# The border of a Mamba2 half and a routed attention half: first weights earlier and in quarters, a shorter top-k search, both rank rows loaded at once, finer waits

## The chip, the cores and the metric

The kernel runs on one core of a Trainium2 chip. The metric is the device time of one execution in microseconds (us); less is better. The core has five engines that run their own instruction streams and meet at semaphores: TensorE (PE, matmuls; PEld is its weight load), VectorE (DVE), ScalarE (ACT), GpSimd (POOL) and SyncE (SP, which here only issues DMAs).

## What is computed

The output is x + mamba(xn) + ffn(xn), with xn the layernorm of x (8 sequences, 1024 tokens, 512 columns, fp32). Cut to what matters:

```python
def _mamba2_block(x, ...):                    # the first half
    zxbcdt = layernorm(x) @ in_proj_w.T       # z 1024, xBC 1280, dt 16 columns
    xBC = silu(causal_conv4(xBC) + conv_b)    # xs, B, C
    ...                                       # 16 heads of 64, state 128
    y = (scan(xs, B, C, dt, A) + D * xs) * silu(z)
    y = y * rsqrt(mean(y * y, -1) + EPS) * gamma
    return x + y @ out_proj_w.T

def _L0_ffn_ref(x, w_qr, w_kvr, w_q, w_kv, w_out, null_kv, null_token):   # the second half
    q_top, q_idx = top_k(einsum('bnd,gd->bgn', x, w_qr), 512)    # 8 sequences, 4 groups
    kv_top, kv_idx = top_k(einsum('bnd,gd->bgn', x, w_kvr), 256)
    q = einsum('bgnd,ged->bgne', x[q_idx], w_q)
    k, v = split(einsum('bgnd,ged->bgne', x[kv_idx], w_kv))      # 8 heads of 64
    v = v * sigmoid(kv_top); k, v = with one null key and value ahead
    o = softmax(q k^T / 8) v  @  w_out * sigmoid(q_top)
    return where(counts > 0, scatter_add(o, q_idx) / counts, null_token)
```

## The kernel before

**Two halves.** The first half walks through 16 blocks of 512 tokens; a block is 4 chunks of 128, so there are 64 chunks. A chunk's chain is: `intra` on PE (32 matmuls `pair<-xdt,de`, line 1313), which needs `xdt` (DVE, line 1639); `y2` (DVE, 1691) adds its result to `yb`; `yz` (1697) multiplies by silu(z); ACT squares; `mean` (DVE, 1701); `root` on POOL; ACT writes the high half; `y_low` (DVE, 1705) the low half of the fp16 pair; then `gate` (PE, 1275) transposes it and `proj` multiplies it by the output weights. Other DVE steps of a chunk are `mask` (1682, 128x2048), `dxs` (1648), `y_in` (1664), `state_out`, `gram_out` and twice `z_silu` (1657).

The second half has 32 items, 4 groups of 8 sequences. An item loads its row of ranks onto all partitions (`rank_load`, SP, line 2412, into `rbc`: first the queries' row, then the keys'), counts them against token numbers with 6 DVE instructions (`rank`, 1802), makes slots (1812), gathers 6 times 128 rows (POOL, 2278), transposes them on PE (`row`, 1347), and then come `q` (PE, 1360), `q_low` (DVE, 1827), `k`, `v`, `max`, `score`, `value`, `oturn` and `out`. 

**The border.** In the last block the 64 rows of router logits (8 sequences, 4 groups, q and kv) are turned (`rank_in`), and the k-th largest value of each is searched bit by bit. A `bit` step is four DVE instructions in a chain: the candidate (1750, xor), the count over 64x1024 (1752), the comparison (1754) and the predicated copy (1756). The steps `ranks` 0 to 6 (1763 to 1777) then make every token's rank in its row, with a memset, an equality, two scans of 2.3 us, three other passes and a cast to fp16. The ranks go to DRAM (`rank_store`, SP, 2400); PE's `slots` (1338) and DVE's `taken` (1783 to 1795) make the table of scores from the same data, which `table_store` writes to DRAM (SP, 2404). The scores' table is needed late: POOL gathers `qsc` from it and the end of an item uses that.

**Weights.** A group has 16 weight slices of 128 columns (4 each for q, k, v and the output), 256 KB each in fp32. A slice is loaded by SP (`weight_in`, 2389), ACT writes the high fp16 half and scales the slice in place (`weight_high`), POOL subtracts (`weight_low`, 2271). All 16 slices of group 0 wait until the last `z` of the first half is done, since their place `w{hi,lo}0` is the place of the Mamba weights; they go through four buffers, two `wst` and two in `xq`. `row_out` writes into `xq`, so it waits for all 16, and so does `q`.

**What sets the order.** `Order` is a planner: each step has an engine, a cost in us and its needs, and is started by a simulated clock, the step that is due first ahead of others. PE's order is a given line; due times of the others follow from it backwards. `bit` and `ranks` are only put into gaps of DVE. The engines' streams are then fixed in this order, and SP's queue also carries the first half's loads (`de<-cum`). At the border, `mamba_done` and `attention` are waits of each engine: PE, DVE, POOL and SP wait there for the table's store (`tab_out`), ACT too, and ACT makes both `keys_id` there.

```python
            def mamba_done():                       # PE, and the like on DVE, ACT, POOL, SP
                q.wait_ge(S.o, NCH)
                q.wait_ge(S.tab_out, 16)
                q.wait_ge(S.rank_out, 16)
```

## Time and profile before

| what | value |
|---|---|
| median of 3 executions | 3883.81 us (3880.89 to 3884.11) |
| profiled execution, device time | 3891.22 us |
| its span in the trace | 3889.9 us |
| its mean granted TensorE clock | 0.968 |
| PE busy | 3607.6 us (93%), 28354 matmuls |
| DVE busy | 2963.8 us (76%) |
| ACT busy | 2544.6 us (65%) |
| POOL busy | 1842.5 us (47%) |
| PE's share of the chain that ended last | 35% (DVE 7%) |

The sum of busy times says that PE is nearly full over the whole; the page's 40 slices of 97 us each show where it is not. PE's row is `4899999999999999999747999999999999999998`, in tenths: it is full but for the first two slices and the three in the middle, 7, 4 and 7, and in the same place the row of the granted clock is `8899999999999999999868999999999999999999`. These three slices are the border, from about 1850 to 2140 us.

### The profile page before, as it was taken

The page shows a single profiled execution, that of the slowest core. Times are in us where ns is not written, and L with a number is a line of the kernel's source. Part 1 is how long each engine was busy: PE and PEld are TensorE (multiplying, and loading weights), DVE is VectorE, ACT ScalarE, POOL GpSimd, SP SyncE. Part 2 cuts the span into 40 slices and gives each one's busy share as a digit, 9 for nine tenths or more (in the row PEclk, how much of TensorE's full clock was granted, in tenths as well). Part 3 has the DMA queues.
Part 4 walks back from the last instruction along what each step waited for, and adds up shares of the span by engine and source line. Part 5 has one row for each costly group of instructions (what it writes and reads, how often), then busy time and mean ns, then how long its engine had stood idle before and what let it go on. Part 6 is the DMA issues. An engine that isn't in the chain of part 4 may idle for free. (4 is left out here: it accounts for less than half of the span.)

```text
span 3889.9 us, 72448 instructions
## 1 busy us (share of the span) xinstructions
PE 3607.6 (93%) x28354; PEld 2160.1 (56%) x28354; DVE 2963.8 (76%) x5374; ACT 2544.6 (65%) x4781; POOL 1842.5 (47%) x1483
## 2 busy tenths in 40 slices
PE   4899999999999999999747999999999999999998
PEld 2455555555555555555424665655666556666655
DVE  3788897878889787888948767777777776777664
ACT  4677777776777777676435666666666766666665
POOL 0233332323333232322337778766655755665565
PEclk8899999999999999999868999999999999999999
DMA  4232233233332233332254334444433533343333
GB/s 122 71 78 66 75 77 73 75 77 85 66 82 77 66 76 79 83 68 51 41 82 121 64 70 70 79 92 86 80 74 69 108 78 68 71 79 74 70 63 42
DMA packets 297669, 294.28 MB, mean 76 GB/s; under 512 B 38663, under 2 KB 223623, under 8 KB 295280
## 3 DMA queue, kind: packets, MB, share of 16 engines
q1 hardware_dynamic: 241008, 186.70, 19.3%
q0 software_dynamic: 56320, 102.94, 15.3%
q8 instruction: 225, 3.69, 0.4%
q14 instruction: 116, 0.95, 0.1%
HBM read 176.19 MB, written 101.71 MB: 71 GB/s over the span
## 5 line engine op out<-in xcount | busy, mean ns | idle before, releaser
L1613 DVE SCALAR_TENSOR_TENSOR cv<-raw,taps,cv 128x512 f32<-128x512 f32 x480 | 427.4, 900 | 69.6 <-ACT cv L2021 66.3
L2305 POOL TENSOR_TENSOR ph<-pf,ph 128x512 f16<-128x512 f32 x256 | 364.4, 1424 | 197.0 <-ACT ph L2164 195.1
L1863 DVE TENSOR_REDUCE smx<-pair 128x2 f32<-128x514 f32 x512 | 349.5, 685 | 98.5 <-PE pair L1401 95.5
L1220 PE MATMUL pair<-xhT,whi 128*128 128x512 f16 x1280 | 383.1, 381 | 0.2
L1896 DVE TENSOR_TENSOR ph<-pf,ph 128x512 f16<-128x512 f32 x256 | 261.7, 1022 | 98.0 <-ACT ph L2164 97.7
L1266 PE MATMUL pair<-whi,xhT 128*128 128x512 f16 x1024 | 325.7, 379 | 0.2 <-DVE gmask L1652 0.2
L1468 PE MATMUL pair<-whi,oT 128*128 128x512 f16 x1024 | 324.8, 379 | 0.5 <-DVE snl L1864 0.2
L1303 PE MATMUL pair<-ohi,yT 128*128 128x512 f16 x1024 | 318.8, 383 | 1.2 <-ACT yT L2078 1.2
L1360 PE MATMUL pair<-xq,whi 128*128 128x512 f16 x1024 | 309.5, 384 | 4.8 <-ACT kb L2093 3.0
L2051 ACT ACTIVATE de<-de,cum 128x128 f32<-128x128 f32 x1024 | 310.1, 392 | 1.0
L2158 ACT ACTIVATE pf<-pair 128x1024 f32<-128x1024 f32 x256 | 262.4, 1025 | 37.1 <-PE pair L1430 31.9
L2310 POOL TENSOR_TENSOR ohl<-of,ohl 128x256 f16<-128x256 f32 x256 | 216.8, 849 | 127.1 <-ACT ohl L2169 124.3
L2164 ACT CAST ph<-pf 128x1024 f16<-128x1024 f32 x256 | 268.7, 1050 | 4.9
L2299 POOL DMA_INDIRECT y<-res,slot_i x128 | 205.7, 1607 | 138.0 <-ACT res L2182 122.2
L1313 PEld LDWEIGHTS pair<-xdt,de 128*128 128x128 f32 x2048 | 243.9, 196 | 13.9 <-issue 7.2
L2278 POOL DMA_INDIRECT gat<-rows,slot_i x192 | 196.8, 1025 | 114.5 <-DVE slot_i L1812 79.9
L1313 PE MATMUL pair<-xdt,de 128*128 128x64 f32 x2048 | 243.1, 278 | 6.5 <-DVE xdt L1639 6.5
L1827 DVE SCALAR_TENSOR_TENSOR qa<-pair,qa 64x512 f16<-64x512 f32 x256 | 176.6, 690 | 93.9 <-ACT qa L2130 90.1
L1220 PE MATMUL pair<-xhT,wlo 128*128 128x512 f16 x640 | 243.3, 380 | 0.0
L1448 PE MATMUL pair<-vhi,ph 128*128 128x65 f16 x2048 | 240.7, 195 | 0.0
L1450 PE MATMUL pair<-vhi,ph 128*128 128x65 f16 x2048 | 240.6, 194 | 0.0
L1449 PE MATMUL pair<-vlo,ph 128*128 128x64 f16 x2048 | 240.1, 193 | 0.0
(248 smaller groups left out, 10170.6 us busy)
## 6 DMA issues: line engine op xcount, KB each, us to landing
de<-cum SPq DMA_DIRECT2D x64, 1024.0 KB, 9.4
...
```

The costliest lines, as they stand in the source:

```text
L1220: ins = pe.matmul(bk[:], w[:, k, ws], xt[:, ha, k, :], start=n == 0, stop=n == 3 * KD - 1)
L1266: pe.matmul(pz[:], xt[:, ha, k, cs], w[:, k, j * 512:(j + 1) * 512], start=n == 0, stop=False)
L1303: ins = pe.matmul(bk[:], yT[:, ha * KI + k, :], w[:, k, :], start=k == 0 and n == 0, stop=k == KI - 1 and n == 2)
L1313: ins = pe.matmul(pw[:, h * HD:(h + 1) * HD], de[ch % 2][:, h, :], xdt[:, h, :], start=True, stop=True)
L1360: ins = pe.matmul(bk[:], w[:, k, ws], xq[:, ha * KD + k, :], start=n_ == 0, stop=n_ == 3 * KD - 1)
L1468: ins = pe.matmul(bk[:], o_[:, ha * KD + k, :], w[:, k, 3 * D:4 * D], start=k == 0 and m == 0, stop=k == KD - 1 and m == 2)
L1613: ve.scalar_tensor_tensor(c_[:], r_[:, t:t + BLK], taps[:, ct, t:t + 1], c_[:], ALU.mult, ALU.add).then_inc(done, 1)
L1863: ve.tensor_reduce(smx[:, qt, 2 * h2:2 * h2 + 2], sc[:, :, 0:NK + 1], AX.X, ALU.max)
L2051: ins = ac.activation(d_[:, h, :], d_[:, h, :], ACT.Relu, bias=cum_t[i % 2][:, c, h:h + 1], scale=-1.0)
L2158: ac.activation(f[:].rearrange("p k q -> p (k q)"), bank("score", n, h)[:], ACT.Exp, scale=SCALE).then_inc(S.pf, 1)
L2164: ac.copy(p_[:, 0], f[:]).then_inc(S.ph, 1)
L2305: po.tensor_tensor(p_[:, 1, 1], f[:, 1], p_[:, 0, 1], ALU.subtract).then_inc(S.plp, 1)
```

## The change

1. **Weights of group 0.** 12 of the 16 slices, those of q, k and v, belong to the first half's end; the last 4, of the output, are loaded in the second half by the items' planner. Slices 0 to 7 wait only for the last convolution, 8 to 15 for the last `z`. For this the Mamba weights are cut in two pairs of tiles, `whi/wlo` (convolved columns) and `zhi/zlo`, and group 0's are four pairs `wq`, `wk`, `wv`, `wo`; the setup's five pieces have 512, 512, 432, 432 and 448 columns in place of 464 each. All slices go through the two `wst` buffers.
2. **The bits.** The candidate is kept as it is to be tried next, so that a step is three DVE instructions (1759, 1765, 1768), with no xor of its own.
3. **The ranks.** The stored row is min(count of equals so far, places left for them) + count of greater so far. It is ready after step 4 of the seven (`RANKED`), without the cast; steps 5 and 6 make what `slots` reads. The memset is a step by itself, `ranks_zero`, and may run earlier. `rank_in` stands earlier in PE's line.
4. **The rank rows.** Both rows of item 0 are loaded at once: the second goes into the place of `ka[0]` (`rbc_k0`).
5. **Waits.** `tab_out` is waited for by ACT's `oturn_out` alone (and by POOL's `qsc`, as before). PE has neither `mamba_done` nor `attention`. `q`, `k`, `v` and `out` each wait for their quarter of the weights, `q` only for four of the six rows. `keys_id(1)` is made after item 0's `v_out`.

The planner gets new costs and needs for these, and moves instructions around the border. The diff, cut to its core:

```diff
+FIRST_SLICES = 12
+CUTS = (0, 512, 1024, 1456, 1888, WC + NH)
-RANKS = (1.4, 0.8, 2.3, 1.3, 1.3, 2.3, 1.1)
+RANKS = (0.75, 2.3, 1.3, 2.5, 1.3, 1.3, 1.3)
+RANKED = 4
...
-        add("DVE", 1.9, ("bit", bit), [("bit", bit + 1) if bit < 31 else ("rank_get", 1)])
+        add("DVE", 1.7, ("bit", bit), [("bit", bit + 1) if bit < 31 else ("rank_get", 1)])
+    add("DVE", 0.9, ("ranks_zero", 0), [("inter", CK * blk - 1)])
...
-    add("SP", 0.5, ("rank_store",), [("ranks", len(RANKS) - 1)], extra=5.0)
+    add("SP", 0.5, ("rank_store",), [("ranks", RANKED)], extra=3.5)
...
-    for k in range(NSP):
-        add("SP", 0.5, ("weight_in", 0, k), [("z", NCH - 1, 1)] + ([("weight_low", 0, k - 4)] if k > 3 else []), extra=9.0)
+    for k in range(FIRST_SLICES):
+        free = ("conv", blk, CONVS[-1]) if k < NSP // 2 else ("z", NCH - 1, 1)
+        add("SP", 0.5, ("weight_in", 0, k), [free] + ([("weight_low", 0, k - 2)] if k > 1 else []), extra=5.0)
...
-        add("SP", 0.5, ("rank_load", 0, kind), [("set_early",), ("rank", 0, QT - 1) if kind else ("rank_store",)], extra=3.0)
+        add("SP", 0.5, ("rank_load", 0, kind), [("set_early",), ("rank_store",)], extra=3.5)
...
-        add("ACT", 0.6, ("row_out", 0, j), [("row", 0, j), ("weight_low", 0, NSP - 1)])
+        add("ACT", 0.6, ("row_out", 0, j), [("row", 0, j), ("z", NCH - 1, 1)])
...
-            whi = sb(mam, "whi", [P, KD, WC], F16)
-            wlo = sb(mam, "wlo", [P, KD, WC], F16)
+            whi, wlo = (sb(mam, f"w{h}", [P, KD, CH], F16) for h in ("hi", "lo"))
+            zhi, zlo = (sb(mam, f"z{h}", [P, KD, DI], F16) for h in ("hi", "lo"))
...
-        wts = [[sb(ctx, f"w{h}0", [P, KD, NW], F16) for h in ("hi", "lo")]]
+        first_w = [[sb(ctx, f"w{s}{h}0", [P, KD, D], F16) for h in ("hi", "lo")] for s in "qk"]
         wst = sb2(ctx, "wst", [P, KD, SC], F32)
-        wts.append([sb(ctx, "whi1", [P, KD, NW], F16)])
+        first_w += [[sb(ctx, f"w{s}{h}0", [P, KD, D], F16) for h in ("hi", "lo")] for s in "vo"]
...
+        rbc_k0 = ka[0][:].rearrange("p h k -> p (h k)")[:, 0:L]
...
@@ PE, qs
-                q.wait_ge(S.xr, RT * (n + 1))
-                q.wait_ge(S.wlo, NSP * (g + 1))
+                q.wait_ge(S.xr, RT * n + QT)
+                q.wait_ge(S.wlo, NSP * g + NSP // 4)
...
@@ DVE, bit (n is 31 to 0)
-                if n < 31:
-                    ve.tensor_scalar(cand, found, 1 << n, None, ALU.bitwise_xor).then_inc(*own.up())
-                    q.wait_ge(*own.now())
                 ve.tensor_scalar(junk, lg, cand.bitcast(F32), 0.0, ALU.is_ge, ALU.add, accum_out=num[:, 1:2]).then_inc(*own.up())
...
-                ve.copy_predicated(found, ok, cand).then_inc(*own.up())
+                flip = 1 << 30 if n == 31 else 3 << n - 1 if n else 1
+                ve.scalar_tensor_tensor(cand, cand, flip, ok, ALU.bitwise_xor, ALU.bitwise_xor).then_inc(*own.up())
...
@@ DVE, ranks
+                    ve.tensor_tensor_scan(rk, gt, zero, 0.0, ALU.add, ALU.add).then_inc(*own.up())
                 elif k == 4:
+                    ve.scalar_tensor_tensor(rk16, re, num[:, 2:3], rk, ALU.min, ALU.add).then_inc(S.topk, 1)
                 elif k == 5:
+                    ve.scalar_tensor_tensor(eq, re, num[:, 2:3], eq, ALU.is_le, ALU.mult).then_inc(*own.up())
                 else:
+                    ve.tensor_tensor(gt, gt, eq, ALU.add).then_inc(S.topk, 1)
...
@@ ACT, row
-                q.wait_ge(S.wlo, NSP)
+                q.wait_ge(S.z_mm, 2 * NCH)
...
@@ ACT, oturn_out
+                q.wait_ge(S.tab_out, 16)
...
@@ SP, weight_in
-                q.wait_ge(S.z_mm, 2 * NCH)
+                q.wait_ge(S.conv_mm, NCT * NBLK)
+                if k >= NSP // 2:
+                    q.wait_ge(S.z_mm, 2 * NCH)
...
@@ SP, rank_load
-                q.wait_ge(S.ranked, RT * n + QT * kind)
-                sp.dma_start(rbc[:], rank_d[b * 2 * G + kind * G + g].partition_broadcast(P)).then_inc(S.rbc[kind], 16)
+                if n:
+                    q.wait_ge(S.ranked, RT * n + QT * kind)
+                sp.dma_start(rbc_k0 if n == 0 and kind else rbc[:], rank_d[b * 2 * G + kind * G + g].partition_broadcast(P)).then_inc(S.rbc[kind], 16)
```

What the planner makes of it is seen in three places. A row gives the line, the operation and its tiles. First **DVE, the last chunk of the first half**, from `xdt` (`xdt<-pair,dt`) through `y2` (`yb<-yb,pair`) to the counts of item 0 (`rjunk,slot_f<-rbc,cst`). Before:

```order
L1639 TENSOR_TENSOR xdt<-pair,dt 128x1024
...
L1691 TENSOR_TENSOR yb<-yb,pair 128x1024
L1763 MEMSET xsT 64x1024
L1764 TENSOR_SCALAR xsT,num<-xin,key 64x1024
L1697 SCALAR_TENSOR_TENSOR yb<-yb,zs 128x1024
...
L1705 SCALAR_TENSOR_TENSOR yhl<-yb,yn,yhl 128x1024
L1775 SCALAR_TENSOR_TENSOR xsT<-xsT 64x1024
L1777 CAST xsT<-xsT 64x1024
L1783 TENSOR_REDUCE xn<-pair 128x64
...
L1802 TENSOR_SCALAR rjunk,slot_f<-rbc,cst 128x640 x4
L1802 TENSOR_SCALAR rjunk,slot_f<-rbc,cst 128x896 x2
```

Now:

```order
L1780 SCALAR_TENSOR_TENSOR xin<-xsT 64x1024
L1665 TENSOR_TENSOR gmask<-pair,cst 128x128
L1782 TENSOR_SCALAR xsT,num<-xin,key 64x1024
L1695 TENSOR_TENSOR de<-de,gmask 128x2048
L1784 TENSOR_TENSOR num<-cst,num 64x1
L1785 SCALAR_TENSOR_TENSOR xsT<-xsT 64x1024
L1652 TENSOR_TENSOR xdt<-pair,dt 128x1024
...
L1704 TENSOR_TENSOR yb<-yb,pair 128x1024
L1710 SCALAR_TENSOR_TENSOR yb<-yb,zs 128x1024
L1714 TENSOR_SCALAR yn<-yn 128x1
L1817 TENSOR_SCALAR rjunk,slot_f<-rbc,cst 128x640
L1718 SCALAR_TENSOR_TENSOR yhl<-yb,yn,yhl 128x1024
```

All the ranks' passes now stand ahead of the last `y2` (four of them ahead of the last `xdt`), where all of them stood behind it, and the first count of item 0 stands ahead of the last `y_low`.

Second, **SP's queue at the border**, from the store of the ranks on (`wst<-wo` and `xq<-wo` are weight slices of the output, `scores<-xn` is the table's store, `null_bc` a row of constants). Before, and then now:

```order
L2389 DMA wst<-wo 128x4x128
L2400 DMA rank<-xsT 64x1024
L2389 DMA wst<-wo 128x4x128
L2389 DMA xq<-wo 128x4x128
L2412 DMA rbc<-rank 128x1024
L2404 DMA scores<-xn 128x64x4
L2412 DMA rbc<-rank 128x1024
L2381 DMA null_bc<-null_tok 128x512
```

```order
L2408 DMA wst<-wkv 128x4x128 x4
L2419 DMA rank<-xsT 64x1024
L2432 DMA rbc<-rank 128x1024
L2432 DMA ka<-rank 128x1024
L2423 DMA scores<-xn 128x64x4
L2398 DMA null_bc<-null_tok 128x512
L2432 DMA rbc<-rank 128x1024
L2408 DMA wst<-wo 128x4x128
```

The store of the ranks and both rows of item 0 are now next to one another, with no weight slice between them, and the table's store stands ahead of the row of item 1 and of all four slices of the output.

Third, **POOL from the last chunk's root on** (`yn<-yn,neghalf`). Before, and then now:

```order
L2271 TENSOR_TENSOR wlo<-wst,whi 128x4x128 x2
L2271 TENSOR_TENSOR wlo<-xq,whi 128x4x128
L2238 TENSOR_TENSOR yn<-yn,neghalf 128x1
L2271 TENSOR_TENSOR wlo<-xq,whi 128x4x128
...
L2271 TENSOR_TENSOR wlo<-wst,whi 128x4x128 x2
L2271 TENSOR_TENSOR wlo<-xq,whi 128x4x128
L2278 DMA gat<-rows,slot_i 128x520 x6
```

```order
L2289 TENSOR_TENSOR wvlo<-wst,wvhi 128x4x128 x2
L2263 DMA y<-ob 128x512
L2258 TENSOR_TENSOR yn<-yn,neghalf 128x1
L2296 DMA gat<-rows,slot_i 128x520 x6
L2263 DMA y<-ob 128x512
L2280 MEMSET pnm 128x384
L2281 MEMSET vhi 128x1040
L2302 DMA qsc<-scores,slot_i 128x4 x2
L2289 TENSOR_TENSOR wolo<-wst,wohi 128x4x128
```

Between the root and the gathers stand no weight slices any more; the first slice of the output stands behind two gathers from the scores' table.

## Rows read from the trace of the kernel before

**Rows 1.** Busy time by stretch: us, busy (instructions) of each engine, PE clock, DMA share, GB/s.
```profile
1985.00:2025.00 40.00, 6.33 (x49) 4.75 (x50) 8.86 (x25) 11.68 (x16) 12.56 (x13) 0.54 0.90 114
2025.00:2066.00 41.00, 30.33 (x152) 14.25 (x150) 35.13 (x84) 18.29 (x32) 22.19 (x22) 0.79 0.44 117
...
2076.00:2110.00 34.00, 30.91 (x242) 17.63 (x242) 30.06 (x52) 24.26 (x37) 29.32 (x25) 1.00 0.54 135
```

**Rows 2.** Timeline of PE: start us, us, line, operation, [idle before <-releaser].
```profile
1858.15 3.68 PE L1313 MATMUL pair<-xdt,de 128*128 128x64 f32 x32
...
1909.70 1.89 PE L1275 MATMUL pair<-id,yhl 128*128 128x128 f16 x16 [8.49 <-DVE yhl L1705]
...
1949.40 7.06 PE L1313 MATMUL pair<-xdt,de 128*128 128x64 f32 x32 [6.13 <-DVE xdt L1639]
1973.37 1.89 PE L1275 MATMUL pair<-id,yhl 128*128 128x128 f16 x16 [16.92 <-DVE yhl L1705]
...
1984.29 0.71 PE L1338 MATMUL pair<-cst,xsT 64*128 64x64 f32 x8
2014.06 1.03 PE L1347 MATMUL pair<-id,gat 128*128 128x128 f16 x8 [29.06 <-DMA gat<-rows,slot_i]
...
2024.76 0.58 PE L1360 MATMUL pair<-xq,whi 128*128 128x512 f16 x1 [3.02 <-ACT kb L2093]
...
2076.23 0.60 PE L1360 MATMUL pair<-xq,whi 128*128 128x512 f16 x2 [1.77 <-ACT xk L2122]
```

**Rows 3.** Timeline of DVE, the last four chunks of the first half.
```profile
1863.81 1.22 DVE L1691 TENSOR_TENSOR yb<-yb,pair 128x1024 f32<-128x1024 f32 x1
...
1868.09 2.27 DVE L1682 TENSOR_TENSOR de<-de,gmask 128x2048 f32<-128x2048 f32 x1
...
1893.14 1.22 DVE L1691 TENSOR_TENSOR yb<-yb,pair 128x1024 f32<-128x1024 f32 x1 [0.72 <-PE pair L1313]
...
1923.97 1.22 DVE L1691 TENSOR_TENSOR yb<-yb,pair 128x1024 f32<-128x1024 f32 x1 [0.60 <-PE pair L1313]
...
1949.18 0.14 DVE L1750 TENSOR_SCALAR key<-key 64x1 int32<-64x1 int32 x1
...
1951.09 0.14 DVE L1750 TENSOR_SCALAR key<-key 64x1 int32<-64x1 int32 x1
...
1956.49 1.22 DVE L1691 TENSOR_TENSOR yb<-yb,pair 128x1024 f32<-128x1024 f32 x1 [3.52 <-PE pair L1313]
...
1961.78 2.28 DVE L1769 TENSOR_TENSOR_SCAN xsT<-xsT 64x1024 f32<-64x1024 f32 x1
```

**Rows 4.** Timeline of SP's queue at the border.
```profile
1984.72 0.52 SPq L2400 DMA_DIRECT2D rank<-xsT  x1
...
1987.98 0.34 SPq L2412 DMA_DIRECT2D rbc<-rank  x1
1988.37 0.43 SPq L2404 DMA_DIRECT2D scores<-xn  x1
1998.39 3.93 SPq L2412 DMA_DIRECT2D rbc<-rank  x1
```

**Rows 5.** DMA issues of 1940 to 2070: KB each, median us from issue to landing.
```profile
scores<-xn SPq DMA_DIRECT2D x1, 128.0 KB, 17.2
```

**Rows 6.** Timeline of DVE at the start of the second half.
```profile
1994.71 0.88 DVE L1802 TENSOR_SCALAR_CACHE_REDUCE rjunk<-rbc,cst 128x640 f16<-128x640 f16 x1 [7.46 <-DMA rbc<-rank]
...
2007.76 1.15 DVE L1802 TENSOR_SCALAR_CACHE_REDUCE rjunk<-rbc,cst 128x896 f16<-128x896 f16 x1 [9.40 <-DMA rbc<-rank]
...
2031.14 1.39 DVE L1827 SCALAR_TENSOR_TENSOR qa<-pair,qa 64x512 f16<-64x512 f32 x2 [4.02 <-ACT qa L2130]
```

**Rows 7.** Timeline of POOL under the ranks' operations of DVE.
```profile
1964.98 4.22 POOL L2271 TENSOR_TENSOR wlo<-wst,whi 128x512 f16<-128x512 f32 x2
```

**Rows 8.** All of POOL's weight slices: ns min/median/max, first and last start.
```profile
L2271 POOL TENSOR_TENSOR wlo<-wst,whi x56: 1145/1160/2130, 1940.9 to 3115.8; 128x512 f16<-128x512 f32 x56
```

More of the change, by code:

```diff
@@ L428, in arrange @@
     alone.run()
-    order = Order(plan, first, [t for step, t in alone.at.items() if alone.nodes[step][0] == "DVE"], ("bit", "ranks"))
+    order = Order(plan, first, [t for step, t in alone.at.items() if alone.nodes[step][0] == "DVE"], ("bit", "ranks", "ranks_zero"))
     arrange_steps(order, line, True)
@@ L620, in arrange_items @@
         elif name in "qkv":
-            after = each("row_out", n, RT) + [("weight_low", n // NB, NSP - 1)]
+            after = each("row_out", n, QT if name == "q" else RT) + [("weight_low", n // NB, NSP // 4 * ("qkv".index(name) + 1) - 1)]
         elif name == "max":
@@ L662, in arrange_items @@
         for e in range(KT):
-            add("ACT", 1.2, ("k_out", n, e), [("k", n, e), two])
+            add("ACT", 1.2, ("k_out", n, e), [("k", n, e), two] + ([("keys_id", 1)] if n == 1 else []))
             add("DVE", 1.4, ("k_low", n, e), [("k_out", n, e)])
@@ L667, in arrange_items @@
         add("SP", 0.5, ("keys", n), each("k_out", n, KT) + [two], extra=4.0)
+        if n == 1:
+            add("ACT", 1.9, ("keys_id", n), [("max", 0, 0)])
         if n % NB < 2:
-            add("DVE", 1.2, ("keys_null", n), [("nulls", n // NB), ("max", n - 2, QT * H // 2 - 1)])
+            add("DVE", 1.2, ("keys_null", n), [("nulls", n // NB), ("max", n - 2, QT * H // 2 - 1)] + ([("keys_id", 1)] if n == 1 else []))
         for k in range(QT * H // 2):
@@ L1733, in nulls @@
                 ins.then_inc(S.nv, 1)
-            found, cand, ok = (key[:, j:j + 1] for j in range(3))
+            cand, ok = (key[:, j:j + 1] for j in range(2))
             ks = cst[0:NR, C_K:C_K + 1]
```

151 lines of the change are left out of this document (76 added, 75 removed).

## The prediction

> **What bounds the kernel now.** Start with the page's 40 slices: PE is at 9 tenths in 35 of them, so a change at the border can only give back what PE loses there. The second view is the table of stretches [rows 1]: from 1985 to 2025 PE is busy for 6.33 of 40.00 us while no engine passes 12.56 us; only the DMA engines are busy (share 0.90). From 2025 to 2066 PE has 30.33 of 41.00 us at a granted clock of 0.79, and from 2076 on it is full at clock 1.00. The third view is PE's timeline [rows 2], with the idle time ahead of each group and what ended it: 16.92 us ahead of the last `gate` (until DVE's `yhl`), 29.06 us ahead of the first `row` (until a gather), 3.02 us ahead of `q`. So the border is a chain through one engine after another, and the sum below is that chain. DVE's timeline [rows 3, 6] and SP's [rows 4] give its links.
>
> I count from T, the start of `y2` of chunk 62, 1923.97 [rows 3], and give places after it as +.
>
> **1. Up to T.** The step `nulls` no longer stands ahead of `y2` of chunk 60: its intra ends at 1858.15 + 3.68 = 1861.83 [rows 2], `y2` starts at 1863.81 [rows 3], so 2.0 us go. The other moves around chunk 60 cancel within 1 us by the same durations, and I take nothing. In chunk 61 `y_low` no longer stands behind `mask` (2.27 [rows 3]): gate 61 came 1909.70 - 1893.14 = 16.56 after `y2`, and the chain of 1.2 us passes, a root and a 1.7 us bit gives 12.2. From there DVE's own work up to the next `y2` sets the pace; by the rows' durations it ends at 27.9 in place of 1923.97 - 1893.14 = 30.83. A bit is 1951.09 - 1949.18 = 1.91 us with the xor of 0.14 in it [rows 3], so about 1.7. **-2.9**, and with the nulls **-4.9**. The setup's other cuts carry the same columns: 0, within 0.5 either way.
>
> **2. From `y2` of chunk 62 to that of 63.** It took 1956.49 - 1923.97 = 32.52 [rows 3]. Now ranks 0 to 3 (0.7, a scan of 2.28 [rows 3], 1.2, a scan and a small one 2.4) stand ahead of the last `xdt`; intra of 7.06 us [rows 2] starts when that is done. Adding DVE's work gives `xdt` done at +30.5 and `y2` at +37.6: **+5.1**. The stored row of ranks is ready at +32.5, under that intra.
>
> **3. From `y2` to the last `gate`.** It took 1973.37 - 1956.49 = 16.88 [rows 2, 3], with all the ranks' passes in DVE's way and weight slices in POOL's: two of them took 4.22 us [rows 7] where a slice alone takes 1.16 [rows 8], and the root stood behind them. Without either it is `y2` 1.2, `yz` 1.2, square 1.2, mean 0.2, root 0.8, high 1.15 and low 1.4, which makes 7.1: **-9.8**. One count of item 0 stands ahead of `y_low`. Its row was stored at +32.5; store 1987.98 - 1984.72 = 3.26 [rows 4], load 3.3 (as the store) to 1994.71 - 1987.98 = 6.73 [rows 4, 6], thus +39 to +42.5, and `y_low` is due at +43.4: hidden, by 1 us at the least. Gate to the end of `slots` stays: 1984.29 + 0.71 - 1973.37 = 11.63 [rows 2], so +56.3.
>
> **4. From the end of `slots` to `q`.** It took 2024.76 - 1985.00 = 39.76 [rows 2]: two weight loads ahead of the row's load, a wait of 7.46, the queries' counts, a wait of 9.40 for the second row [rows 6], gathers, rows and `keys_id`. Both rows are there now before the last `gate`. The six counts (0.88 to 1.15 [rows 6]) are done at +50, ahead of `slots`' end, gathers land from +54 to +60, and what stays is the rows of PE, 1.9 us of one `keys_id` and four of the `row_out`: `q` at +62.8, **6.5** us behind `slots`. **-33.3**. PE's waits for the table's store and for the sixteenth slice, which stood here, cover nothing else: by the new order the slices of q, k and v are through POOL before `slots` ends.
>
> So far -4.9 + 5.1 - 9.8 - 33.3 = **-42.9**; `q` of item 0 at 1981.9.
>
> **5. What is late next: the table's store.** It moves 128 KB in 17.2 us [rows 5], since its pieces are 16 bytes. Before, everybody waited for it anyway. Now SP issues it at about +58.6, and behind it on the same queue the row of item 1, the constants' row and the slices of the output. Does it hold them? The row issued at 1998.39 behind the store of 1988.37 landed at 2007.76 [rows 4, 6], 2.2 us after 1988.37 + 17.2 = 2005.6; so I take it that it does. The first count of item 1 stands on DVE ahead of item 0's `q_low`, which so comes not 2031.14 - 2024.76 = 6.4 [rows 2, 6] but about 17 us after `q`; PE runs out of banks by then. **+10.7**, and the keys' null columns, which wait for `keys_id(1)`, **+0.8**.
>
> **6. Four more slices in the items.** From 2076 to 2110 POOL is busy for 29.32 of 34.00 us [rows 1], and the items' first stretch now has 20 slices instead of 16: 4 x 1.16 [rows 8], taken whole as less than a fifth of POOL's time is free there, minus that fifth: **+3.5**. At most 4.6, at least 0.
>
> The sum is -42.9 + 11.5 + 3.5 = **-27.9** us. The profiled execution took 3891.22 us; 3863.3 after. It is 7.41 above the median of the runs shown, so I forecast 3855.9, **3856 us**. On the clock: PE's 30.33 us of 2025 to 2066 ran at 0.79 [rows 1]; had they run at 1.00, 6.4 us less. A shorter standstill ahead of them could give a part back; none is in the sum, all of it is in the range.
>
> **Rivals.**
>
> *A, the loads pass the table's store.* For it: a transfer of 16 byte pieces leaves bandwidth, and the second row may have landed just when its own 6.7 us were over, 1998.39 + 3.93 of issue + 6.7 = 2009. Against it: it landed right behind the store. Term 5 loses its 10.7: -38.6 us, **3845**. Chance 0.15. "DMA: Bandwidth & Descriptors" of the Trainium skill says in its section on queues, rings and completion order that completion is not first in, first out for an issuing engine, which is this rival's rule; it also has descriptors consumed in ring order, which is mine. The row of 2007.76 fits both.
>
> *C, the slices in the first half's end cost it what they save.* Twelve slices now stand among the last chunks' steps, on ACT (which waits there for their DMAs) and on POOL. Two slices under the ranks' passes took 4.22 us [rows 7], 2.1 each against 1.16 [rows 8]. If each of 12 delays a chunk's chain by its own 1.16 us, 13.9 us are gone: **3870**. For it: ACT and POOL stand in these chunks' chains (square, high, root). Against it: the stretches have idle time on both. Chance 0.17. "SBUF — State Buffer" of the Trainium skill, section "Who interferes with whom", tells of one pair of ports that VectorE and GpSimd hold against each other for a whole instruction, when VectorE reads two operands from SBUF and GpSimd reads SBUF too. The 2.1 us agree, as 1.16 and a wait for such a pass of 1.0; by it the 12 slices cost up to 12 such waits, 12 us, and the time would be near C's.
>
> *D, slower: the table's store itself takes longer.* It now runs beside slices, gathers, `y` stores and broadcasts. POOL's `qsc` waits for it, and stands ahead of the output's slices and item 1's gathers; DVE's counts and SP's loads stand behind it as well. Above 17.2 each us costs one; it decides from 17.2 + 27.9 = 45 us on. At 60 us the kernel would take **3899**. Against it: the queue before was as full (DMA share 0.90 [rows 1]) and it took 17.2. Chance 0.04.
>
> *E, hardly anything.* The orders show that the change does what it says, so for less than 7.8 us (0.2%, about what a measurement of this kernel can tell from no change) terms 3 and 4 would need a new wait of 20 us that I do not see: 0.04, around **3880**.
>
> **The numbers.** Forecast 0.60, A 0.15, C 0.17, D 0.04, E 0.04. The forecast's own range is 3848 (the clock's 6.4 and 1 of chunk 60) to 3864 (a row load of 9.4 us ahead of `y_low` costs 3, term 6 and four slices one more each, and 3 for C in part). With A at 3845 minus the clock's share, and C at 3870 plus 2: **3839 to 3872**. Faster by over 0.2%: 0.60 + 0.15 + 0.17 = 0.92; within 0.2% 0.04; slower 0.04.
>
> **What would show it.** In the changed profile: `y2` of chunk 62 near 1919, `y2` of 63 some 37.6 behind it, `gate` 7 behind that without a wait on POOL or on the row's load; `slots` done 56 us after T; `q` 6.5 after `slots` and near 1982; then DVE standing for some 10 us on the row of item 1 until the table's store has landed, and `q` of item 1 about 63 us after that of item 0, against 2076.23 - 2024.76 = 51.5 [rows 2]. A shows as no such wait; C as ACT or POOL naming slices ahead of `y_high`, root or `skip`; D as POOL idle on the store for tens of us. I am wrong in kind if `q` of item 0 is later than 2000.

## The result, and the profile after

The changed kernel takes **3864.45 us** (median of 5, 3862.79 to 3869.49), the kernel before 3883.81 us beside it (5 runs, 3879.9 to 3885.21): ratio 0.9955, 95% interval 0.994 to 0.9969. That is 19.4 us faster where 27.9 were forecast. It is inside the range of 3839 to 3872, but 0.5 us outside the forecast's own 3848 to 3864, and nearer to rival C's 3870 than to 3856. The profiled execution after took 3869.49 us (span 3867.8), 21.7 less than the one before. Both profiled executions are above the medians of their kernels, by 5.0 and 7.4 us.

The sum is best compared stretch by stretch. Each number is in us, the difference of two starts in the timelines of the two profiled executions, one for each kernel (T is y2 of chunk 62, q n the first matmul of item n's `q`):

| stretch | before | after | change | forecast |
|---|---|---|---|---|
| start to y2 of 56 | 1747.74 | 1746.82 | -0.9 | 0 |
| y2 of 56 to y2 of 57 | 30.50 | 38.57 | **+8.1** | 0 |
| y2 of 57 to T | 145.73 | 145.00 | -0.7 | **-4.9** |
| T to y2 of 63 | 32.52 | 39.90 | +7.4 | +5.1 |
| y2 of 63 to gate | 16.88 | 7.05 | -9.8 | -9.8 |
| gate to end of slots | 11.63 | 11.12 | -0.5 | 0 |
| end of slots to q 0 | 39.76 | 6.04 | -33.7 | -33.3 |
| q 0 to q 1 | 51.47 | 63.80 | +12.3 | +11.5 |
| q 1 to q 3 | 105.19 | 111.17 | +6.0 | +3.5 |
| q 3 to q 12 | 523.15 | 510.87 | **-12.3** | 0 |
| q 12 to the end | 1185.33 | 1187.46 | +2.1 | 0 |

PE's timeline after, with the rows that answer to [rows 2]:

```profile
1752.50 1.04 PE L1335 MATMUL pair<-cst,logit 128*64 128x128 f32 x8
...
1764.12 1.89 PE L1249 MATMUL pair<-cst,dts 128*16 128x128 f32 x8 [4.96 <-DVE xin L1752]
...
1858.72 1.97 PE L1259 MATMUL pair<-cst,xsT 128*128 128x128 f32 x8 [6.52 <-DVE xsT L1632]
...
1963.20 7.06 PE L1327 MATMUL pair<-xdt,de 128*128 128x64 f32 x32 [9.52 <-issue]
...
1977.34 1.89 PE L1289 MATMUL pair<-id,yhl 128*128 128x128 f16 x16 [7.08 <-DVE yhl L1718]
...
1987.74 0.72 PE L1343 MATMUL pair<-cst,xsT 64*128 64x64 f32 x8
...
1994.50 0.80 PE L1365 MATMUL pair<-xq,wqhi 128*128 128x512 f16 x2
...
2014.81 0.59 PE L1380 MATMUL pair<-xk,wkhi 128*128 128x256 f16 x2 [9.58 <-DVE qa L1842]
```

The wait of 16.92 us ahead of the last `gate` is 7.08 now, that of 29.06 us is gone, and `q` of item 0 comes 6 us behind `slots`. The wait ahead of the last `intra` grew from 6.13 to 9.52 us. Two waits are new: 4.96 us at 1764, in the last block, long before the border, and 9.58 us at 2014.81, in item 0. DVE's timeline after says what they are (`xin` of line 1752 are the two copies of the router logits, `rank_get`):

```profile
1753.64 0.68 DVE L1752 COPY xin<-pair 64x512 f32<-64x512 f32 x1 [0.75 <-PE pair L1335]
...
1763.39 0.67 DVE L1752 COPY xin<-pair 64x512 f32<-64x512 f32 x1
...
1772.28 1.23 DVE L1652 TENSOR_TENSOR xdt<-pair,dt 128x1024 f32<-128x1024 f32 x1 [6.36 <-PE pair L1259]
...
1925.09 2.55 DVE L1768 SCALAR_TENSOR_TENSOR key<-key 64x1 int32<-64x1 int32 x1
...
1930.39 1.22 DVE L1704 TENSOR_TENSOR yb<-yb,pair 128x1024 f32<-128x1024 f32 x1
...
1951.32 3.85 DVE L1780 TENSOR_TENSOR_SCAN xin<-xsT 64x1024 f32<-64x1024 f32 x1
...
1970.29 1.22 DVE L1704 TENSOR_TENSOR yb<-yb,pair 128x1024 f32<-128x1024 f32 x1 [3.56 <-PE pair L1327]
...
2012.35 0.88 DVE L1817 TENSOR_SCALAR_CACHE_REDUCE rjunk<-rbc,cst 128x640 f16<-128x640 f16 x1 [17.75 <-DMA rbc<-rank]
```

The first: PE is done with both halves of the logits at 1753.5, but DVE copies the second half at once and the first only 9.8 us later, behind the convolution's work. The next user of that bank (a buffer for PE's results), the last block's `cum`, waits for the late copy. In the kernel before, PE turned the halves 19.3 us apart, each was copied 0.7 and 3.1 us after the start of its turn, and no wait of PE ended on `xin`:

```profile
1774.08 0.60 PE L1330 MATMUL pair<-cst,logit 128*64 128x128 f32 x4
...
1793.42 0.60 PE L1330 MATMUL pair<-cst,logit 128*64 128x128 f32 x4
```

```profile
1774.79 0.68 DVE L1741 COPY xin<-pair 64x512 f32<-64x512 f32 x1 [1.54 <-PE pair L1330]
...
1796.48 0.67 DVE L1741 COPY xin<-pair 64x512 f32<-64x512 f32 x1
```

The second: DVE stands 17.75 us before the first count of item 1, ahead of item 0's `q_low`. ACT stands there as well, until the load of the first output slice, and SP's queue shows why both are late:

```profile
2013.16 0.63 ACT L2128 ACTIVATE wohi<-wst 128x512 f16<-128x512 f32 x1 [14.39 <-DMA wst<-wo]
```

```profile
1991.94 0.37 SPq L2423 DMA_DIRECT2D scores<-xn  x1
1997.62 6.78 SPq L2398 DMA_DIRECT2D null_bc<-null_tok  x1
2004.51 0.36 SPq L2432 DMA_DIRECT2D rbc<-rank  x1
2004.91 0.43 SPq L2408 DMA_DIRECT2D wst<-wo  x1
```

SP itself stands for 6.78 us at the issue behind the table's store, so the row of item 1 leaves 12.6 us after the store, not right behind it. The store landed 16.5 us after its issue (17.2 before [rows 5]), and POOL's gather from the table starts at 2009.22, 17.3 us after the issue:

```profile
scores<-xn SPq DMA_DIRECT2D x1, 128.0 KB, 16.5
```

### The profile page after: what moved, and what is told of

It reads as the page before. It is cut to its first block, busy times and chain, and to the rows that moved or that the text cites. A ratio compares the mean times of both kernels' runs of the same rounds, so it can differ in the third digit from the quotient of the medians.

```text
span 3867.8 us, 72420 instructions
## 1 busy us (share of the span) xinstructions
PE 3607.0 (93%) x28354; PEld 2160.3 (56%) x28354; DVE 2962.5 (77%) x5342; ACT 2539.6 (66%) x4781; POOL 1838.9 (48%) x1483
## 3 DMA queue, kind: packets, MB, share of 16 engines
q0 software_dynamic: 56320, 102.94, 15.1%
## 4 chain that ended last, share of the span: by engine, by line
PE 79%; DVE 9%; POOL 4%; issue 3%; DMA 3%; ACT 2%; SPq 0%; DVEq 0%; POOLq 0%; ACTq 0%
PE pair L1234 10%; PE pair L1280 8%; PE pair L1317 8%; PE pair L1365 7%; PE pair L1480 6%; PE pair L1327 6%; PE pair L1394 4%; PE pair L1380 4%; PE pair L1308 3%; PE pair L1299 2%; PE pair L1440 2%; PE pair L1441 2%; DVE smx L1880 2%; PE pair L1410 2%; PE pair L1289 1%
## 5 line engine op out<-in xcount | busy, mean ns | idle before, releaser
L1626 DVE SCALAR_TENSOR_TENSOR cv<-raw,taps,cv 128x512 f32<-128x512 f32 x480 | 429.4, 905 | 66.6 <-ACT cv L2039 63.4
L1280 PE MATMUL pair<-zhi,xhT 128*128 128x512 f16 x1024 | 325.7, 379 | 1.2 <-ACT ob L2101 1.2
L2202 ACT ACTIVATE res<-pair,qsc 128x512 f32<-128x512 f32 x128 | 87.9, 687 | 231.6 <-PE pair L1480 227.1
L1440 PE MATMUL pair<-qa,ka 128*128 128x512 f16 x512 | 194.6, 380 | 24.1 <-issue 22.3
```

Source lines behind the costliest of these rows:

```text
L1280: pe.matmul(pz[:], xt[:, ha, k, cs], w[:, k, j * 512:(j + 1) * 512], start=n == 0, stop=False)
L1440: pe.matmul(o, ka[u][:, h, j * P:(j + 1) * P], qa[u][:, h, :], start=True, stop=False)
L1626: ve.scalar_tensor_tensor(c_[:], r_[:, t:t + BLK], taps[:, ct, t:t + 1], c_[:], ALU.mult, ALU.add).then_inc(done, 1)
```

## The experiments

Every run is a variant of the changed kernel. The table takes the same differences from each one's profiled execution, so that a run can be read where its edit acts; T is shown too, as it differs by some us between executions for reasons ahead of the edit. Runs with a ratio have four executions or more; the others (e2, e4, e6, e7, e8, e10, e11) have one, and are read by these stretches alone. Six runs whose edits act before q 1 and leave the number of slices alone (e1, e2, e3, e4, e10, e11) take 107.38 to 109.71 us from q 1 to q 3, so the changed kernel's 111.17 there is itself some 2 us high. From q 3 to q 12 the runs fall into two groups, 511 to 512 and 513 to 515.

| run | y2 56 to 57 | T | T to y2 of 63 | slots to q 0 | q 0 | q 0 to q 1 | q 1 to q 3 | q 3 to q 12 | span |
|---|---|---|---|---|---|---|---|---|---|
| changed | 38.57 | 1930.39 | 39.90 | 6.04 | 1994.50 | 63.80 | 111.17 | 510.87 | 3867.8 |
| e1_get | 30.93 | 1922.60 | 39.91 | 6.07 | 1986.84 | 62.67 | 108.93 | 514.26 | 3856.4 |
| e2_row_first | 38.58 | 1931.53 | 39.91 | 5.78 | 1995.47 | 63.37 | 108.80 | 511.17 | 3865.7 |
| e3_store_late | 38.57 | 1930.00 | 39.91 | 5.13 | 1993.28 | 63.04 | 107.38 | 513.87 | 3864.1 |
| e5_store_last | 38.32 | 1929.40 | 39.91 | 5.82 | 1993.32 | 61.79 | 114.10 | 514.40 | 3871.0 |
| e9_store1k | 38.58 | 1931.52 | 39.91 | 5.85 | 1995.44 | 52.06 | 109.77 | 513.84 | 3859.0 |
| e11_store_act | 38.32 | 1928.62 | 39.67 | 5.30 | 1991.86 | 66.43 | 109.71 | 511.35 | 3863.0 |
| e7_coarse | 38.31 | 1931.06 | 39.91 | 19.65 | 2009.11 | 52.84 | 112.60 | 511.88 | 3872.7 |
| e4_ranks3 | 38.32 | 1928.95 | 36.71 | 5.83 | 1989.66 | 62.23 | 109.31 | 511.48 | 3857.4 |
| e10_ranks123 | 38.58 | 1930.84 | 34.00 | 5.00 | 1989.92 | 64.31 | 108.78 | 514.40 | 3865.8 |
| e6_slices16 | 38.58 | 1931.37 | 39.92 | 5.00 | 1994.56 | 65.05 | 108.73 | 513.23 | 3865.6 |
| e8_one_row | 38.59 | 1934.58 | 36.60 | 5.69 | 1995.87 | 62.23 | 109.65 | 513.79 | 3865.9 |
| e12_best | 30.93 | 1924.06 | 36.70 | 5.10 | 1984.10 | 53.05 | 109.59 | 514.83 | 3847.9 |

**The late copy.** The steps of the plan are moved by a small list:

```diff
+MOVES = ((("rank_get", 0), ("rank_get", 1)),)       # step, and the step behind which it goes
+    for step, behind in MOVES:
+        plan.remove(step)
+        plan.insert(plan.index(behind) + 1, step)
```

> The changed kernel with one DVE step moved: the copy of the first half of the logits (rank_get 0) directly behind that of the second half, where it stood some 10 us later. Theory (the late copy holds a PSUM bank back): PE's wait of 4.96 us ahead of the last block's cum goes, y2 of chunk 57 follows that of 56 by 30.5 to 31.5 us instead of 38.6, q of item 0 comes 7 to 8.5 us earlier (near 1986.5), and the kernel takes about 8 us less than the changed one, 3856. Rival (the bits and the last block's work on DVE set the pace, the wait is only where it shows): chunks 57 to 60 give the 8 us back, q of item 0 moves by less than 3 us.

From y2 of 56 to that of 57 it is 30.93 us in place of 38.57, `q` of item 0 comes 7.7 us earlier and 3855.57 us is the median (ratio to the kernel before, run beside it, 0.9939, 0.9922 to 0.9956). The rival falls: chunks 58 to 62 give nothing back. PE's wait is gone:

```profile
1758.87 1.05 PE L1261 MATMUL pair<-cst,dts 128*16 128x128 f32 x8
```

In the planner bit 31 needs only the second copy, in both kernels, so nothing there makes the first one urgent; with both halves turned at once in the pulled-forward `rank_in` that cost something.

**Who waits for the table's store?** First the row of item 1 alone is put ahead of it, then the first two output slices as well.

```diff
+MOVES = ((("table_store",), ("rank_load", 1, 0)),)    # e2_row_first
+MOVES = ((("table_store",), ("weight_in", 0, 13)),)   # e3_store_late
```

> The changed kernel with the table's store moved on SP's queue behind the load of item 1's row; the output's slices stay behind it. Theory of the prediction (DVE's first count of item 1, which waits for that row, holds q_low back): q of item 0 to q of item 1 falls from 63.8 to about 53 us. Rival (ACT stands at the same time at weight_high of the first output slice, whose load is behind the store as well, ahead of its own q_out of item 0; its wait ended last by 0.8 us): 62 to 64 us, the time as that of the changed kernel within 2 us, and DVE waits on ACT's qa instead of on the row.

63.4 us: the rival on ACT held. The row is there at 2000.31, and ACT still stands until 2015.01 for its slice. DVE's own wait is now for a third load behind the store, the null value `nvf`:

```profile
2015.01 0.63 ACT L2140 ACTIVATE wohi<-wst 128x512 f16<-128x512 f32 x1 [15.46 <-DMA wst<-wo]
```

```profile
2015.37 0.17 DVE L1746 CAST nkl<-nkf 64x8 f16<-64x8 f32 x1 [11.83 <-DMA nvf<-null_v]
```

So the step of the prediction named one of two waits that end within 0.8 us of one another.

> The changed kernel with the table's store moved behind item 1's row and the first two slices of the output on SP's queue. Both theories of the queue (row alone, or row and slices): neither waits for the store, q of item 0 to q of item 1 falls from 63.8 to 51 to 54 us, and the whole takes 8 to 11 us less. Rival (it is the DMA engines' load, not the queue's order, or POOL's gathers from the table, which still wait for the store, are due then): the 10 us come back as a wait of PE on POOL or on out before q of item 3.

63.0 us, and a ratio of 0.9961 (0.9947 to 0.9975): the time stays, and both queue theories failed. The rival had named POOL's gathers, and they are in the chain. The timelines of this run, first POOL, then ACT, then PE:

```profile
2013.51 1.04 POOL L2314 DMA_INDIRECT qsc<-scores,slot_i  x1 [21.17 <-DMA scores<-xn]
...
2015.82 1.20 POOL L2301 TENSOR_TENSOR wolo<-wst,wohi 128x512 f16<-128x512 f32 x1
```

```profile
2019.93 0.63 ACT L2140 ACTIVATE wohi<-wst 128x512 f16<-128x512 f32 x1 [12.28 <-DMA wst<-wo]
```

```profile
2027.38 1.45 PE L1422 MATMUL pair<-ka,qa 128*128 128x258 f16 x6 [13.16 <-DMA ka<-ka]
```

The wait of 9.58 us became one of 13.16, further on. POOL's gather from the table stands ahead of its output slice, the third slice's load waits for that, and ACT has this slice ahead of item 0's second `k_out`. So the store was moved behind everything of item 0, and the gathers with it:

```diff
+MOVES = ((("table_store",), ("keys", 0)), (("qscore", 0, 0), ("gather", 1, 5)), ...)   # 8 gathers
```

> The changed kernel with the table's store moved on SP's queue behind the keys' copy of item 0 (so behind all four output slices and both rows of item 1), and POOL's eight gathers from the table for items 0 and 1 moved behind item 1's last gather of rows. What the run with the store behind two slices showed was a chain: store, POOL's gather from the table, POOL's output slice, load of the third slice, ACT's high half of it, which stands ahead of item 0's k_out. Theory (the store blocks whatever is queued behind it for its 17 us, on SP and through POOL; with nothing due behind it the wait is gone): q of item 0 to q of item 1 falls from 63.8 to 51 to 55 us, q of item 3 comes 8 us earlier at least, and the whole takes 7 to 11 us less than the changed kernel. Rival (that stretch is filled by DVE's work and by POOL's slices, and the store only covers it): 60 us or more, and PE waits for DVE's snl or for gat instead.

61.8 us to q 1, 114.1 from there to q 3, ratio 0.9955 (0.9939 to 0.9972): no gain again. Now SP's next two issues behind the store take 14.64 us, and DVE waits for the row of item 2:

```profile
2011.40 0.62 SPq L2435 DMA_DIRECT2D scores<-xn  x1
2012.07 14.64 SPq L2420 DMA_DIRECT2D wst<-wq  x2
```

```profile
2033.39 0.88 DVE L1829 TENSOR_SCALAR_CACHE_REDUCE rjunk<-rbc,cst 128x640 f16<-128x640 f16 x1 [12.54 <-DMA rbc<-rank]
```

Three places, three waits of about the same length. That left the store itself. Its pieces are made larger, which changes the order of the table's rows, and DVE makes the rows' numbers for the gathers:

```diff
-sp.dma_start(table_d.rearrange("(k p) g -> p k g", p=P), table...)
+sp.dma_start(table_d.rearrange("(p k) g -> p k g", p=P), table...)
+ve.tensor_scalar(tab_lo[:], slot_i[n % NSLOT][:, 0:QT], P - 1, 6, ALU.bitwise_and, ALU.logical_shift_left)
+ve.scalar_tensor_tensor(tab_i[n % NSLOT][:], slot_i[n % NSLOT][:, 0:QT], 7, tab_lo[:],
+                        ALU.logical_shift_right, ALU.bitwise_or)
```

> The changed kernel with the table of scores in another row order in DRAM (row 64 p + k in place of 128 k + p), so that its store has 128 pieces of 1 KB instead of 8192 of 16 B; DVE makes the rows' numbers for POOL's gathers from the table with two small operations per item more. Theory (8192 small pieces are what blocks SP's queue for 17 us, wherever it stands): the store lands within 5 us, SP's issue of the constants' row takes 0.4 us instead of 6.8, q of item 0 to q of item 1 falls from 63.8 to 51 to 55 us and no wait of 9 us or more is left between q of item 0 and q of item 3; the whole takes 8 to 12 us less than the changed kernel. Rival (that stretch is bound by DVE's counts, maxima and POOL's slices once the store is gone): less than 5 us off in q of item 0 to q of item 3. The two operations per item cost at most 1 us in all.

52.06 us to q 1, the wait is gone and no new one of 9 us has come: median 3859.04, ratio 0.9937 (0.992 to 0.9953). Its DMA issues and SP's queue:

```profile
scores<-xn SPq DMA_DIRECT2D x1, 128.0 KB, 4.2
```

```profile
1993.09 0.32 SPq L2432 DMA_DIRECT2D scores<-xn  x1
1997.05 0.33 SPq L2407 DMA_DIRECT2D null_bc<-null_tok  x1
1997.51 0.35 SPq L2441 DMA_DIRECT2D rbc<-rank  x1
```

The same 128 KB take 4.2 us, and SP's next issue 0.33 in place of 6.78. Of the 11.7 us that q 0 to q 1 gives, the span shows 8.8 and the medians 5.4; from q 3 on the run takes 3.4 us more than the changed kernel, where "at most 1 us" was expected. 2.1 of them lie in item 9 (57.76 us to the next item's `q`, 55.65 in the changed kernel). Only the two kernels with the two small operations (0.17 and 0.23 us for each of 32 items), this one and e12_best with 58.00, take over 56 us there; the other variants take 55.6 to 55.8. In both PE waits about 2 us ahead of item 9's maxima:

```profile
2523.54 0.61 PE L1412 MATMUL pair<-ka,qa 128*128 128x258 f16 x4 [1.94 <-issue]
```

So this part goes with the two operations; how they bring the wait about was not followed up.

**Another queue.** The store from ACT's queue, behind its last `row_out` of item 0 (`ac.dma_start` in place of `sp.dma_start`):

> The changed kernel with the table's store issued from ACT's queue, behind its last row_out of item 0. Theory A of the prediction in its stronger form (what is held is the order in SP's own queue, the DMA engines still serve another queue): loads of item 1's row and of the output's slices land within 7 us of their issue while the store runs, and q of item 0 to q of item 1 is 53 to 58 us. Rival (the DMA engines themselves are full with the small pieces, busy 0.9 in all 16, so a load beside the store takes as long as the store, or half as long): the row lands 10 to 17 us after its issue and q to q is 59 us or more.

66.4 us. The store takes longer there, and the row issued 1.2 us behind it, on SP, lands 14.8 us after its issue:

```profile
scores<-xn ACTq DMA_DIRECT2D x1, 128.0 KB, 22.9
```

```profile
2008.11 0.88 DVE L1829 TENSOR_SCALAR_CACHE_REDUCE rjunk<-rbc,cst 128x640 f16<-128x640 f16 x1 [15.77 <-DMA rbc<-rank]
```

The row was issued at 1993.30. SP's issue of it took 0.37 us, so SP's queue was free, and from 1992 to 2012 the DMA engines were busy for 0.78 of the time at 62 GB/s. So rival A falls in its stronger form too: the small pieces delay a load from another queue as well. That it is the shared DMA engines which they fill is argued from that share. The Trainium skill has the sharing in "DMA: Bandwidth & Descriptors", section "Issuing engines are not separate DMA queues": transfers of several issuers run on the same 16 engines and interleave; the 22.9 us and the 14.8 us agree with it.

**The finer waits.** PE waits for the store in `attention` again, and `q` for all six rows. The kernel before had such a wait in `mamba_done` as well, which stays out:

```diff
+            def attention():                      # PE
+                q.wait_ge(S.tab_out, 16)
-                q.wait_ge(S.xr, RT * n + QT)
+                q.wait_ge(S.xr, RT * (n + 1))
```

> The changed kernel with two of its finer waits undone: PE waits for the table's store at the start of the second half, as before, and q of every item waits for all six rows. Theory on the first: PE's rows of item 0 start only when the store has landed, 17.3 us after its issue, so that q of item 0 comes 18 to 24 us later (2012 to 2019), of which 9 to 12 come back at once, as the row and the slices have then landed too: the whole takes 8 to 13 us more. Theory on the second (q's coarse wait is what made items 3 to 12 slower in the kernel before, 523 us against 511): that stretch goes back to 519 to 525 us. Rival on the second (a phase in which DVE and POOL hold each other up, which started in another way): it stays at 510 to 515.

```profile
2009.11 1.04 PE L1368 MATMUL pair<-xq,wqhi 128*128 128x512 f16 x2 [14.46 <-DMA scores<-xn]
```

The wait stands behind item 0's rows (the last of them start at 1993.53), not ahead of them as was expected. `q` of item 0 is 14.6 us later (18 to 24 expected), and 11.0 come back by q 1: with the store as it is, PE's freedom from it is worth 3.7 us at q 1 (2061.95 against 2058.30), not 14. The second theory fell: q 3 to q 12 takes 511.88 us, so q's coarser wait alone doesn't make this stretch as slow as before.

**DVE's order ahead of the last xdt.** `ranks` 3 goes behind `xdt`; then 1 and 2 too, with 5 and 6 behind `yz`:

```diff
+MOVES = ((("ranks", 3), ("xdt", 63)),)                                      # e4_ranks3
+MOVES = ((("ranks", 3), ("xdt", 63)), (("ranks", 2), ("xdt", 63)),
+         (("ranks", 1), ("xdt", 63)), (("ranks", 6), ("yz", 63)), (("ranks", 5), ("yz", 63)))   # e10
```

> The changed kernel with ranks 3 (a small operation and a scan, 3.4 us there) moved from ahead of the last xdt to just behind it, under its intra. Theory (DVE's order ahead of the last xdt is what makes 39.9 us from y2 of chunk 62 to that of 63): y2 of 63 comes 3.3 us earlier, the stored row is ready 0 to 1.2 us later, slots end 3.3 us earlier, and q of item 0 comes 1.5 to 3.3 us earlier, as the counts are done before slots. Rival (the row's chain over the store and the two loads ends the border): q of item 0 comes 0 to 1.2 us later.

T to y2 of 63 is 36.71, 3.2 us less, and T to q 0 is 60.7 where it was 64.1: all of it reaches q. The one execution took 3858.78 us.

> The changed kernel with ranks 1, 2 and 3 moved behind the last xdt and ranks 5 and 6 behind the last yz. Theory (DVE's order ahead of the last xdt sets y2 of chunk 63; moving ranks 3 alone took 3.2 us out and gave them all to q): 39.9 us from y2 of chunk 62 to that of 63 become 33 to 35.5, slots end 4.5 to 7 us earlier, and q of item 0 comes 3 to 6 us earlier than the changed kernel's place behind y2 of chunk 62. Rival (the row's chain of store, loads, counts and gathers ends the border once gate is early): no more than the 3.2 us of ranks 3 alone, with PE's rows waiting on gathers.

34.00, and T to q 0 is 59.1: of 5.9 us ahead of y2, 1.4 come back as a later `gate` (8.40 in place of 7.05 behind y2) and 0.6 ahead of the end of slots, while slots to q is 1.0 shorter, so 5.0 are left, 1.6 more than with ranks 3 alone. PE's rows don't wait for gathers, so the rival's chain isn't the bound yet. The span doesn't show these 1.6 us; the later items of this run took more.

**Slices, and one row at a time.** `FIRST_SLICES = 16`; and `rank_load(0, 1)` behind the queries' counts, into `rbc`, with the planner's needs as before.

> The changed kernel with all 16 slices of the first group in the first half's end (12 before). Theory (slices in the items cost 1 to 1.5 us each there, and ACT's wait for the output slices ahead of item 0's q_out is the price of the last four): q of item 0 to q of item 3 falls from 175.0 by 4 to 12 us, while q of item 0 comes 1 to 4 us later, as four slices stand behind the last z on POOL and ACT: in sum 2 to 8 us less. Rival (rival C of the prediction, slices under the last block cost as much as they save): q of item 0 comes 5 us later or more, nothing in sum.

`q` of item 0 comes at the same time (1994.56), and q 0 to q 3 takes 173.8 against 175.0. Neither theory held: at q 0 the four slices cost nothing. From q 1 to q 3, where POOL now makes 6 slices in place of 10 (5 in the kernel before), it takes 108.73 us, not clearly less than the 107.38 to 109.71 of the runs with all 10.

> The changed kernel with the second rank row of item 0 loaded only after the queries' counts and into the same tile, as before. Theory (both rows at once take one load, 6 to 9 us, out of the chain, of which the slack of the last proj covers a part): slot_i of item 0, 5.3 us ahead of the start of slots now, comes 5 to 8 us later, and q of item 0 comes 5 to 8 us later. Rival (the last gate and proj cover it): q of item 0 within 2 us.

1.4 us later at q 0, as the rival said, but the run is no clean test. With these needs the planner changed its order from chunk 60 on: T comes 4.2 us later and T to y2 of 63 is 3.3 us shorter. From y2 of 63, `q` comes 24.7 us later against 24.2. DVE waits 1.08 us for the second row; the planner put the counts of the queries ahead of `y_low` and the other load is hidden behind gate and proj:

```profile
1980.33 1.15 DVE L1817 TENSOR_SCALAR_CACHE_REDUCE rjunk<-rbc,cst 128x896 f16<-128x896 f16 x1 [1.08 <-DMA rbc<-rank]
```

So loading both rows at once gives some 0.5 us in this order, where a load of its own in the chain would have cost 6.7 us by [rows 4, 6].

**Together.** e1_get, e4_ranks3 and e9_store1k in one kernel:

> The changed kernel with the three edits that gave something, together: the first half of the logits copied at once, ranks 3 behind the last xdt, and the table's store in pieces of 1 KB. Theory (they lie in different stretches and add): y2 of chunk 57 comes 7.6 us earlier, y2 of chunk 63 3.2 more, q of item 0 to q of item 1 takes 52 to 53 us, q of item 1 comes 20 to 23 us earlier than in the changed kernel (near 2036.5), and the kernel takes 17 to 23 us less than it: 3842 to 3847, a ratio to the kernel before of 0.989 to 0.991. Rival (a part comes back in the items, as 3 us of the 11.7 did with the store in pieces of 1 KB alone): 12 to 16 us less, 3848 to 3853.

Median 3845.39 us (3843.44 to 3849.27), ratio to the kernel before 0.991 (0.989 to 0.993): 19.1 us less than the changed kernel's median, with a wider interval since the kernel before spread over 3870.65 to 3886.57 in this comparison. T to q 0 is 60.0 and q 0 to q 1 53.05, so the three add as expected (3842 to 3847). The changed kernel was not run beside it; against the kernel before the two intervals, 0.989 to 0.993 and 0.994 to 0.9969, don't meet.

## Why the prediction came out as it did

**The number owes something to luck.** Between the first y2 of the table and q 3 the time came out 17 us above the forecast's sum (+8.1, +4.2, +2.3, +0.8 and +2.5 are the main misses), and 12.3 us that no point had came to its help in the items. Without these 12.3 the two profiled executions differ by 9.8 us, and the kernel would be near 3874 to 3877 us: an estimate, from 3883.81 - 9.8 and 3864.45 + 12.3, and outside the range. (PE's row of 40 slices has 34 at 9, not 35; nothing rests on it.)

**Point 1, up to T: wrong.** It looked only at the places where the order of DVE changed from chunk 60 on, and took what `rank_in` does in the stretch before, between y2 of 56 and of 57, as nothing. It cost 8.1 us, and e1_get gave 7.6 of them back. It also forecast -4.9 for chunks 60 and 61 and -0.7 came. The nulls' 2.0 us did go (y2 of 60 follows its intra without a pause), but intra itself came later, as the last block's `open` waits 6.52 us for DVE's `xsT`, where it waited 2.85. In chunk 61 `y_low` no longer waits (gate 12.6 us behind y2, 12.2 forecast), but 2.4 us went in the row of 1925.09: an operation on 64 numbers that takes 0.15 us took 2.55, while POOL was at this:

```profile
1924.96 2.66 POOL L2254 TENSOR_TENSOR yb<-yb,dxs 128x1024 f32<-128x1024 f32 x1
```

"SBUF — State Buffer" of the Trainium skill, section "Who interferes with whom", has this as an exclusive lock between a VectorE operation with two SBUF inputs and a GpSimd one that reads SBUF; the two rows end within 0.02 us of one another, so the trace agrees. The new `bit` ends in such a two-input operation, and the price of 1.7 us for a bit had nothing for that. Of its 32 executions ten took more than the usual 0.15 us, 8.0 us in sum over it; the `copy_predicated` that it replaced took 0.21 each time. After and before, ns min/median/max:

```profile
L1768 DVE SCALAR_TENSOR_TENSOR key<-key x32: 151/152/2554, 1765.8 to 1948.8; 64x1 int32<-64x1 int32 x32
```

```profile
L1756 DVE COPY_PREDICATED_SCALAR key<-key x32: 207/207/210, 1798.7 to 1952.8; 64x1 int32 x32
```

**Point 2: the term was 2.3 us short** (+5.1, measured +7.4). The cause is of the same kind: the first scan took 3.85 us instead of 2.28 beside POOL's y_skip (`yb<-yb,dxs`, 1950.23, 2.80 us), and a small operation 1.10 beside a weight slice, where e4_ranks3 has it at 0.14. I had priced DVE's passes alone. e4_ranks3 shows that the order ahead of `xdt` was the step, since moving one pass gave its whole length.

**Points 3 and 4: right, to 0.4 us** (-9.8 and -33.7). Both rest on waits whose end a row named. Nothing came of the clock's 6.4 us that the range allowed for: from q 0 to q 1 the granted clock is 0.73, 0.76 before, and PE is busy for 37.19 us, 36.71 before.

**Point 5: right in size** (+12.3, forecast +11.5), and right that the store is late next, but by a narrower mechanism than what runs. Not one load stands behind it; SP's queue, a load from another queue than the store's, POOL's gathers and ACT's slices all do, and three reorderings left the 10 us in place. Only the pieces' size removed them. That e7_coarse lost so little says the same: the gain of taking PE off the store had already been spent in the next wait.

**Point 6: near in size, but not for its reason.** +3.5 was forecast for four slices (4 x 1.16 less a fifth is 3.7), +6.0 came in the profiled execution, and the six runs named above have +2.2 to +4.5. e6_slices16, which takes four slices out of this stretch, still has +3.5. So it is mostly not the slices' own time. In that execution a part is the clock: from q 1 to q 2 PE is busy for 43.40 us at a granted clock of 0.95, 41.95 at 0.99 before. What else it is was not separated.

**Rival C** has no run without the 12 slices. The long delays of points 1 and 2 stand beside y_skip, which the kernel before has too; beside a slice stands the operation of 1.10 us. e6_slices16 has four slices more ahead of q 0, and `q` of item 0 no later.

**What no point had: -12.3 us from q 3 to q 12.** The orders of POOL and DVE are the same there in both kernels. Before, one operation of 0.19 us took 2.3 to 2.4 us in each of six items running, beside POOL, then ACT's `res` stood behind it and PE waited up to 1.82 us. The granted clock was 0.98 to 0.99 in four of the six and 1.00 in two. The kernel before, DVE, POOL and PE:

```profile
2234.15 2.40 DVE L1871 SCALAR_TENSOR_TENSOR pnl<-shift,snl 128x32 f32<-128x32 f16 x1
```

```profile
2234.73 1.75 POOL L2305 TENSOR_TENSOR ph<-pf,ph 128x512 f16<-128x512 f32 x1
```

```profile
2237.54 0.50 PE L1409 MATMUL pair<-id,shift 128*8 128x128 f16 x4 [1.82 <-ACT res L2182]
```

After, all of these take 0.19 us, and PE has no such wait. One item (from q 3 to q 4) in the table of stretches, before and then after; behind the length stand the busy times of PE, its weight load, DVE, ACT and POOL, the granted clock, the DMA share and GB/s:

```profile
2181.42:2239.94 58.52, 55.07 (x548) 35.15 (x547) 41.28 (x92) 36.14 (x54) 46.43 (x39) 0.98 0.40 73
```

```profile
2169.47:2225.50 56.03, 54.04 (x548) 34.23 (x547) 38.91 (x93) 35.41 (x54) 43.74 (x37) 1.00 0.39 76
```

The item is 2.5 us shorter with the same matmuls, 1.0 of it in PE's busy time at the other clock, 1.5 in its waits. Over the six items the difference is 8.9 us. The other 3.4 lie in items 9 and 11, where the operation takes its 0.19 us in both kernels but PE's busy time before is 1.6 us longer in each, at a granted clock of 0.97. Item 11 before, and after:

```profile
2643.70:2704.57 60.87, 56.46 (x547) 34.35 (x546) 43.56 (x92) 39.18 (x62) 38.75 (x36) 0.97 0.43 89
```

```profile
2621.29:2680.34 59.05, 54.84 (x547) 33.75 (x546) 45.15 (x93) 39.03 (x62) 38.71 (x36) 1.00 0.43 92
```

The variants at 513 to 515 us have this lower clock in item 11 as well (but for e9_store1k, with its wait in item 9), but none of the twelve has the long operation: it takes 0.19 us in all of them in these items. So it looks like a meeting of two engines in time that the kernel before fell into and repeated from item to item. That the border's new timing took it out of step is argued, not shown; that q's coarser wait alone doesn't bring it about is shown. What started it, and what would start it again, stays open. The kernel before has one profiled execution, so no run shows either whether its other executions have it.
